# Expert merge in four 32-column strips, in a (head, token of a quarter) layout, with VectorE making the merge weights

## The chip, the cores and the metric

One core of one Trainium2 chip. The metric is the device time of one execution in microseconds. The kernel before took 1320.61 us, the median of 3 runs (1315.15 to 1321.42).

## The reference, cut to what matters

32 tiles of 128 tokens by 256 features pass through a gated attention-like block and then a feed-forward block. The change touches the expert part of the second:

```python
q = hidden_states @ Wq.T                              # 4 heads, two halves of 64
sim = einsum('pbthn,hkpn->pbthk', q, keys)            # 128 keys for each half and head
sx, ix = top_k(sim[0], 8); sy, iy = top_k(sim[1], 8)
all_scores  = sx[..., :, None] + sy[..., None, :]     # 64 pairs for each head
all_indices = ix[..., :, None] * 128 + iy[..., None, :]
scores, pk = top_k(all_scores, 8)                     # 8 experts for each head
down, up = down_embed[indices], up_embed[indices]     # 4096 experts; indices clamp
w = silu(einsum('btd,bthkd->bthk', hidden_states, down)) * softmax(scores)
experts_states = einsum('bthk,bthkd->btd', w, up)
out = mlp(hidden_states) + experts_states             # hidden 1024, gated with silu
```

`hidden_states` is the layer-normed token. Each token has 4 x 8 = 32 expert rows; an index from 4095 up means the last row of the table.

## The kernel before, in words

The kernel handles 27 of the 32 tiles by gathering expert rows ("gathered" tiles, the list `G`) and 5 by products with the whole table ("dense" tiles, `DT`). All work is laid out by hand in 27 windows, one for each gathered tile, each of 8 segments (`GROUPS`), and all five engines run through the same windows and segments in their own program order. Tables at the top (`NORM_AT`, `SIMS_AT`, `RAISE_AT` and so on) place the steps of the dense tiles; `attending` places the attention steps of later tiles. Window c computes tile c's experts, and beside them the norm, key scores and indices of tile c + 1.

In the layout of before, a partition is a token. For a gathered tile:

- `norm_h` (VectorE, segment 0) makes the normed tile `h` (two buffers) and, at line 560, the dot of every token with the last table row, column 0 of `dots`. `turn_h` (TensorE, L1025) transposes it and ScalarE copies it to `ht_g`.
- `sims` (TensorE, segment 1, L1033): four matmuls, 128 tokens x 512 keys, f32, into two banks `ps_sim`. Here `wk_sb` is the product of the query weights and the keys, 8 blocks (half, head) of 128 columns.
- `key_tops`, `pair_tops`, `decode` and `weights` (VectorE, segments 2 to 5) find the 8 best keys of each block, the 8 best pairs of each head, the 32 indices `idx` and the softmax weights `pv`.
- GpSimd gathers slot by slot (L454): one indirect DMA brings for each of the 128 partitions the table row (down and up, 512 floats) that `idx` names. Four slots make a group, and a ring of 6 groups holds them. GpSimd waits for `rows_used` before it reuses a place. Rows past the table's end but one are left as they are.
- `dot` (VectorE, L703) multiplies the tile with the down half of each slot's row and sums. After a group's four dots ScalarE takes SiLU (`silu_dots`, L878), and VectorE multiplies with `pv` (`weigh`, L713), issued after the first dot of the next group.
- `diags` (ScalarE, L886) makes four 128x128 diagonal matrices, identity times a column of `w`, and one more, `diag_last`, for the last row. `diag` has 3 buffers. In a segment it stands ahead of other ScalarE work and of `silu_dots` of the current group.
- `experts` (TensorE, L1069, two segments after the group's own) multiplies each diagonal with the up half of the rows into `ps_g`. The MLP's down products (L1055) go into the same bank. `finish` (VectorE, L730) adds it to the tile.

SP issues the loads of `x` and `ctx` (L375, L376), the table blocks (L391, L400) and the stores (L381), each after a wait on its source, in program order. Line 1045 is the MLP's up product, L1098 and L1107 the dense tiles' score and raise products, L929 their SiLU.

Of the kernel before, what the change touches and what calls it, by code (L numbers as in the profile page):

```python
# [14 lines left out]
P = 128  # L15
TOPK = 8
# [66 lines left out]
def gated_block(nc, x, ctx, attn_w, cols, wq, keys_t, table, last_row, wg_t, wu_t, wd_t,  # L83
# [18 lines left out]
    DIAGS = 3  # L102
    QUAD = 32
    HALF_T = QUAD // 2
    assert GROUPS == 8 and SLOTS == QUAD and XS == QUAD
# [89 lines left out]
    with ExitStack() as stack:  # L195
# [9 lines left out]
        attn_sb = sb("attn_sb", [P, 4, P])  # L205
# [14 lines left out]
        wp_attn, wg_attn, wt_attn, wz_attn = (attn_sb[:, k, :] for k in range(4))  # L220
# [5 lines left out]
        h = sb("h", [P, 2, D])  # L226
# [4 lines left out]
        pv = sb("pv", [P, 2, SLOTS + 1])  # L231
        dots = sb("dots", [P, 2, SLOTS + 1])
        silu = sb("silu", [P, 2, SLOTS + 1])
        w = sb("w", [P, 2, SLOTS + 1])
# [20 lines left out]
        onehot = sb("onehot", [P, NH2 * TOPK, TOPK], BF16)  # L255
        picked = sb("picked", [P, NH2 * TOPK, TOPK], BF16)
# [8 lines left out]
        diag = sb("diag", [P, DIAGS, GS, P])  # L265
        diag_last = sb("diag_last", [P, P])
# [13 lines left out]

        wq_sb = weight_t[0:KN, 0:NH2 * D].rearrange("p (a b) -> p a b", b=D)
# [58 lines left out]
        diag_ready = sem("diag_ready")  # L340
# [30 lines left out]
        def _(sp):  # L371
# [32 lines left out]
            sp.dma_start(attn_sb[:, :, :], attn_w).then_inc(attn_loaded, 16)  # L404
# [35 lines left out]
        def _(pool):  # L440
# [19 lines left out]
        def _(dve):  # L460
# [89 lines left out]
            def norm_h(n):  # L550
# [4 lines left out]
                else:  # L555
                    dve.tensor_scalar(h[:, n.i % 2, :], x1_of(n), mean, rstd, ALU.subtract,
                                      ALU.mult).then_inc(h_ready, 1)
                    dve.wait_ge(h_ready, n.i + 1)

                    ffn_chain.did(dve.tensor_tensor_reduce(products[:, 0, :], h[:, n.i % 2, :], last_sb[:, 0:D], 1.0, 0.0, ALU.mult,  # L560
                                                           ALU.add, dots[:, n.i % 2, 0:1]))

            def sim(ph):
                return ps_sim[ph // HEADS][:, NKEYS * (ph % HEADS):NKEYS * (ph % HEADS + 1)]

            def key_tops(n):
# [4 lines left out]
                for ph in range(NH2):  # L571
                    made = dve.max(top_of[n.dense][:, ph, :], sim(ph))  # L572
                ffn_chain.did(made)
                ffn_chain.settle_apart()
                for ph in range(NH2):
                    made = dve.max_index(top_ix_of[n.dense][:, ph, :], top_of[n.dense][:, ph, :], sim(ph))  # L576
                    if ph % HEADS == HEADS - 1:
                        made.then_inc(s_taken[ph // HEADS], 1)
# [20 lines left out]
            def key_numbers(n):  # L599
# [13 lines left out]
                ffn_chain.did(dve.tensor_tensor(picked[:, :, :].rearrange("p (f k) a -> p f k a", k=TOPK),  # L613
# [4 lines left out]
                ffn_chain.did(dve.tensor_reduce(key_no[:, :], picked[:, :, :], AX_X, ALU.add))  # L618
# [18 lines left out]

            def weights(n):
# [5 lines left out]
                ffn_chain.did(dve.scalar_tensor_tensor(out=pv[:, n.i % 2, 1:SLOTS + 1], in0=idx[:, n.i % 2, :],  # L644
                                                   scalar=float(LAST), in1=prob[:, :], op0=ALU.is_lt, op1=ALU.mult))
                ffn_chain.settle()
                ffn_chain.did(dve.tensor_reduce(pv[:, n.i % 2, 0:1], clamped[:, :], AX_X, ALU.add))
# [595 lines left out]
```

## Time and profile before

| | |
|---|---|
| runs, median (lowest to highest) | 1320.61 us (1315.15 to 1321.42) |
| profiled execution: its own time | 1321.23 us |
| its span, first to last instruction | 1319.4 us |
| mean granted TensorE clock, share of full speed | 0.972 |
| TensorE busy / weight loads | 1146.1 us (87%) / 971.2 us (74%) |
| VectorE busy | 992.5 us (75%) |
| ScalarE busy | 563.5 us (43%) |
| GpSimd busy | 919.9 us (70%) |
| DMA, mean | 77 GB/s |

Busy shares are means over stages with different limits. An f32 matmul of the program shows as two records, each with a weight load of its own, and a record's end is modelled: those that follow each other overlap in the rows. "Idle before, releaser" tells how long an engine stood still ahead of a group, and what ended it. "issue" is time in which an engine waited for nothing that the profile shows.

### The profile page before, as it was taken

Reading aid. Unit: us, or ns where it says so; the run is one execution under the profiler, and the core shown is the slowest. Engines: PE = TensorE matmul, PEld = TensorE weight load, DVE = VectorE, ACT = ScalarE, POOL = GpSimd, SP = SyncE. Lnnn points to the kernel's source line nnn. Section 1 sums busy time; section 2 is a strip of 40 time slices with the busy share of each in tenths; the row PEclk is TensorE's granted clock in tenths of the full one; section 3 lists DMA queues with packets and bytes.
Section 4 is the critical chain, followed back from the end, with each engine's and each line's share of the span. In section 5 each row is a group of like instructions: output and inputs, shape, how many; then the busy total and the mean of one; then the engine's idle time right before and its main releaser. Section 6 shows DMA issues by size and latency. Waiting matters only on the chain. (4 is left out here: it accounts for less than half of the span.)

```text
span 1319.4 us, 22839 instructions
## 1 busy us (share of the span) xinstructions
PE 1146.1 (87%) x6360; PEld 971.2 (74%) x6360; DVE 992.5 (75%) x5131; ACT 563.5 (43%) x1505; POOL 919.9 (70%) x876
## 2 busy tenths in 40 slices
PE   5487878899888889988888998889889997988998
PEld 4275577788767778877678887768878776877887
DVE  5877886778788867877877876897787688777653
ACT  1253344544334464433545443444643434454343
POOL 3677566677766776776677677667767766676774
PEclk9699899999999999999999999999999999999999
DMA  4333222133322122432222232322223232112232
GB/s 163 103 98 92 65 76 61 52 96 94 115 55 59 51 61 72 115 95 68 59 56 53 74 108 78 88 66 52 60 69 110 76 88 64 44 44 55 81 96 68
DMA packets 109727, 101.52 MB, mean 77 GB/s; under 512 B 47596, under 2 KB 84588, under 8 KB 109152
## 3 DMA queue, kind: packets, MB, share of 16 engines
q0 software_dynamic: 69120, 57.72, 17.3%
q1 hardware_dynamic: 40048, 42.21, 10.1%
q8 instruction: 50, 0.82, 0.3%
q14 instruction: 77, 0.63, 0.2%
q10 hardware_dynamic: 432, 0.14, 0.0%
HBM read 264.64 MB, written 4.19 MB: 204 GB/s over the span
## 5 line engine op out<-in xcount | busy, mean ns | idle before, releaser
L454 POOL DMA_INDIRECT rows<-in_table,idx x864 | 907.1, 1050 | 387.1 <-issue 264.4
L1069 PE MATMUL ps_g<-rows,diag 128*128 128x256 f32 x1728 | 427.4, 392 | 54.2 <-ACT diag L886 54.2
L886 ACT ACTIVATE diag<-consts_sb,w 128x128 f32<-128x128 f32 x864 | 275.4, 389 | 405.0 <-DVE w L713 404.9
L1069 PEld LDWEIGHTS ps_g<-rows,diag 128*128 128x128 f32 x1728 | 327.9, 196 | 123.8 <-ACT diag L886 69.2
L703 DVE CUSTOM_DVE_ANT_0 products<-h,rows 128x256 f32<-128x256 f32 x864 | 347.2, 418 | 23.1 <-DMA rows<-in_table,idx 17.4
L1033 PE MATMUL ps_sim<-wk_sb,ht_g 128*128 128x512 f32 x216 | 106.1, 637 | 22.4 <-ACT ht_g L867 11.2
L1045 PE MATMUL ps_u<-ht_g,wu_sb 128*128 128x128 f32 x864 | 110.7, 283 | 14.5 <-DVE mlp_m L721 14.5
L1045 PEld LDWEIGHTS ps_u<-ht_g,wu_sb 128*128 128x128 f32 x864 | 105.2, 199 | 15.5 <-DVE mlp_m L721 15.5
L1045 PE MATMUL ps_a<-ht_g,wg_sb 128*128 128x128 f32 x864 | 106.4, 276 | 0.0
L1045 PEld LDWEIGHTS ps_a<-ht_g,wg_sb 128*128 128x128 f32 x864 | 103.8, 192 | 2.0
L1055 PE MATMUL ps_g<-wd_sb,mlp_m 128*128 128x256 f32 x432 | 102.9, 381 | 0.0
L1033 PEld LDWEIGHTS ps_sim<-wk_sb,ht_g 128*128 128x128 f32 x216 | 41.5, 203 | 69.2 <-issue 51.5
L878 ACT ACTIVATE silu<-dots 128x5 f32<-128x5 f32 (+1 forms) x216 | 43.5, 201 | 107.1 <-DVE dots L703 104.4
L1055 PEld LDWEIGHTS ps_g<-wd_sb,mlp_m 128*128 128x128 f32 x432 | 81.3, 190 | 10.6
L713 DVE TENSOR_TENSOR w<-silu,pv 128x5 f32<-128x5 f32 (+1 forms) x216 | 35.2, 163 | 63.6 <-ACT silu L878 63.2
L1098 PE MATMUL ps_sim<-ht_d,down_t 128*128 128x128 f32 x640 | 78.6, 276 | 0.0
L1098 PEld LDWEIGHTS ps_sim<-ht_d,down_t 128*128 128x128 f32 x640 | 76.1, 192 | 1.0
L1107 PE MATMUL ps_d<-up_sb,weight_t 128*128 128x256 f32 x320 | 74.6, 381 | 0.0
L703 DVE DVE_READ_ACCUMULATOR2_ANT dots<- 128x1 f32 x864 | 71.2, 82 | 0.0
L469 DVE SCALAR_TENSOR_TENSOR sc<-sc 128x1 f32<-128x1 f32 x288 | 63.3, 220 | 8.9
L1107 PEld LDWEIGHTS ps_d<-up_sb,weight_t 128*128 128x128 f32 x320 | 60.2, 190 | 7.9
L576 DVE FIND_INDEX8 top_ix_g<-top_g,ps_sim 128x8 uint16<-128x128 f32 x216 | 58.0, 291 | 0.0
(139 smaller groups left out, 1386.0 us busy)
## 6 DMA issues: line engine op xcount, KB each, us to landing
up_sb<-in_table SPq DMA_DIRECT2D x48, 512.0 KB
rows<-in_table,idx POOLq DMA_INDIRECT x864
x_sb<-in_x SPq DMA_DIRECT2D x32, 128.0 KB, 2.3
ctx_sb<-in_ctx SPq DMA_DIRECT2D x32, 128.0 KB, 2.9
out_y<-o_sb SPq DMA_DIRECT2D x32, 128.0 KB
wg_sb<-in_wg_t SPq DMA_DIRECT2D x1, 1024.0 KB, 8.7
wu_sb<-in_wu_t SPq DMA_DIRECT2D x1, 1024.0 KB, 10.6
wd_sb<-in_wd_t SPq DMA_DIRECT2D x1, 1024.0 KB, 12.6
```

The source lines that it names most:

```text
L454: pool.indirect_dma_start(rows[:, GS * (n % RING) + j, :], None, table, bass.IndirectOffsetOnAxis(ap=idx[:, c.i % 2, GS * g + j:GS * g + j ...
L469: chain.did(dve.scalar_tensor_tensor(out=scratch, in0=y, scalar=y, in1=hv, op0=ALU.mult, op1=ALU.mult))
L576: made = dve.max_index(top_ix_of[n.dense][:, ph, :], top_of[n.dense][:, ph, :], sim(ph))
L703: made = dve.tensor_tensor_reduce(products[:, s % GS, :], h[:, c.i % 2, :], rows[:, GS * (n % RING) + s % GS, 0:D], 1.0, 0.0, ALU.mult, AL ...
L878: act.activation(silu[:, c.i % 2, a:b], dots[:, c.i % 2, a:b], ACT.Silu).then_inc(silu_ready, 1)
L886: made = act.activation(diag[:, n % DIAGS, j - 1, :] if j else diag_last[:, :], ident, ACT.Copy, scale=w[:, c.i % 2, GS * g + j:GS * g + j ...
L1033: made = pe.matmul(ps_sim[f][:, :], ht_of(n)[:, kt, :], wk_sb[:, kt, 512 * f:512 * (f + 1)], start=(kt == 0), stop=(kt == KT - 1))
L1045: made = pe.matmul(of[:, P * q:P * (q + 1)], weights_[:, kt, cols_], ht_of(n)[:, kt, :], start=(kt == 0), stop=(kt == KT - 1))
L1055: made = pe.matmul((ps_d if n.dense else ps_g)[:, 0:D], mlp_m[:, gates[key] % 2, P * q:P * (q + 1)], wd_sb[:, HC * hf + q, :], start=(n.de ...
L1069: made = pe.matmul(ps_g[:, 0:D], diag[:, n % DIAGS, j - 1, :] if j else diag_last[:, :], up, start=(s == 0), stop=(s == SLOTS))
L1098: made = pe.matmul(of[:, P * j:P * (j + 1)], down_t[:, kt, row:row + P], ht_of(d)[:, kt, :], start=(kt == 0), stop=(kt == KT - 1))
L1107: made = pe.matmul(ps_d[:, 0:D], weight_t[:, P * (XC * k + j):P * (XC * k + j + 1)], up_sb[:, k % 2, j, :], start=False, stop=(k == BLOCKS ...
```

## The change

A partition of a gathered tile's expert work is no longer a token. The tile's tokens are cut into four quarters of 32; partition 32 * head + t works for one head and for token t of each of the four quarters. Where an array had 4 heads along the free axis, it now has 4 quarters. Dense tiles keep the old layout.

- Key scores: 4 matmuls of 128 weight columns and 512 moving columns become 32 of 32 weight columns and 256 moving columns, one for each (bank, quarter, half of the features, head). Each writes a strip of 32 partitions, and neighbours in the order write different strips.
- SP copies the normed tile `h` with its last-row dot (one more column) into `h_quarters`, 16 transfers of 32 partitions for each tile, in two buffers. `h` now has one buffer, and `norm_h` waits for the copies of the tile before and for its transpose.
- A group is one rank k for the four quarters. The dots read `h_quarters`, and the gather takes column 8 * quarter + k of `idx`.
- The weights of the last row are four (one for each quarter), with a SiLU of their own.
- `diags` and its 891 ScalarE activations go. VectorE's `merges` makes all four merge matrices of a group in one product: a stacked 32x32 identity [128, 32] times four columns of `w`, 128x4x32. For the first group of a tile it makes `merge_last` too.
- `experts`: four matmuls with 32 weight columns, 128 partitions deep, each into its own 32-partition strip of `ps_g`; the last row takes four instead of one.
- `onehot` and `picked` move into `pair_sum`; the weights of two setup products move into `weight_t`.

```diff
@@ buffers
-        h = sb("h", [P, 2, D])
+        h = sb("h", [P, D + 1])
+        h_quarters = sb("h_quarters", [P, 2, QUARTERS, D + 1])
-        onehot = sb("onehot", [P, NH2 * TOPK, TOPK], BF16)
-        picked = sb("picked", [P, NH2 * TOPK, TOPK], BF16)
+        onehot = pair_sum[:, :, :, :].rearrange("p h a b -> p (h a b)").bitcast(BF16).rearrange("p (f a) -> p f a", a=TOPK)
-        diag = sb("diag", [P, DIAGS, GS, P])
-        diag_last = sb("diag_last", [P, P])
+        ident_quad = sb("ident_quad", [P, QUAD])
+        merge = sb("merge", [P, DIAGS, GS, QUAD])
+        merge_last = sb("merge_last", [P, QUARTERS, QUAD])
@@ SP
+            def load_quarters(n):
+
+                sp.wait_ge(h_ready, n.i + 1)
+                sp.wait_ge(last_dotted, n.i + 1)
+                need(sp, dots_ready, GROUPS * (n.i - 1))
+                for q in range(QUARTERS):
+                    for hd in range(HEADS):
+                        sp.dma_start(h_quarters[QUAD * hd:QUAD * (hd + 1), n.i % 2, q, :],
+                                     h[QUAD * q:QUAD * (q + 1), :]).then_inc(quarters_landed[n.i % 2], 16)
...
             load_down(0)
             load_down(1)
+            load_quarters(G[0])
             for win in range(windows + 1):
                 for seg in range(GROUPS):
+                    if seg == 1 and win + 1 < windows:
+                        load_quarters(G[win + 1])
@@ GpSimd
-                            bass.IndirectOffsetOnAxis(ap=idx[:, c.i % 2, GS * g + j:GS * g + j + 1], axis=0),
+                            bass.IndirectOffsetOnAxis(ap=idx[:, c.i % 2, TOPK * j + g:TOPK * j + g + 1], axis=0),
@@ VectorE, norm_h
+                    if n.i > 0:
+                        dve.wait_ge(quarters_landed[(n.i - 1) % 2], QUARTERS_LANDED * ((n.i - 1) // 2 + 1))
+                        dve.wait_ge(a_ready, a_fill["turn", False, n.i - 1] + 1)
@@ VectorE, dot
                     if s == 0:
-                        dve.wait_ge(ffn_steps, ffn_chain.n)
+                        dve.wait_ge(last_dotted, min(c.i + 2, gathered_tiles))
+                        dve.wait_ge(quarters_landed[c.i % 2], QUARTERS_LANDED * (c.i // 2 + 1))
...
+                made = dve.tensor_tensor_reduce(products[:, s % GS, :], h_quarters[:, c.i % 2, s % GS, 0:D],
+                                                rows[:, GS * (n % RING) + s % GS, 0:D], 1.0, 0.0, ALU.mult, ALU.add,
+                                                dots[:, c.i % 2, s:s + 1])
@@ VectorE, new
+            def merges(n):
+
+                c, g = G[n // GROUPS], n % GROUPS
+                dve.wait_ge(w_ready, n + 1)
+                need(dve, rows_used, n + 1 - DIAGS)
+                if g == 0:
+                    dve.tensor_tensor(merge_last[:, :, :], ident_quad[:, :].unsqueeze(1).broadcast_to([P, QUARTERS, QUAD]),
+                                      w[:, c.i % 2, 0:QUARTERS].unsqueeze(2).broadcast_to([P, QUARTERS, QUAD]),
+                                      ALU.mult).then_inc(merge_ready, 1)
+                cols_ = slice(QUARTERS + GS * g, QUARTERS + GS * (g + 1))
+                dve.tensor_tensor(merge[:, n % DIAGS, :, :], ident_quad[:, :].unsqueeze(1).broadcast_to([P, GS, QUAD]),
+                                  w[:, c.i % 2, cols_].unsqueeze(2).broadcast_to([P, GS, QUAD]),
+                                  ALU.mult).then_inc(merge_ready, 1)
...
                         if self.s % GS == 0 and n >= 0:
                             weigh(n)
+                        if self.s % GS == 1 and n >= 0:
+                            merges(n)
@@ ScalarE
-            def diags(n):
-                c, g = G[n // GROUPS], n % GROUPS
-                act.wait_ge(w_ready, n + 1)
-
-                need(act, rows_used, n + 1 - DIAGS)
-                for j in range(0 if g == 0 else 1, GS + 1):
-                    made = act.activation(diag[:, n % DIAGS, j - 1, :] if j else diag_last[:, :], ident, ACT.Copy,
-                                          scale=w[:, c.i % 2, GS * g + j:GS * g + j + 1])
-                made.then_inc(diag_ready, 1)
...
-                    if group > 0:
-                        diags(group - 1)
@@ TensorE, sims
+                        for q in (2 * f, 2 * f + 1):
+                            for kt in range(KT):
+                                keys_of = wk_sb[:, kt, :].rearrange("p (f h k) -> p h f k", f=2, k=NKEYS)
+                                for hd in range(HEADS):
+                                    to = ps_sim[f][QUAD * hd:QUAD * (hd + 1), 2 * NKEYS * (q % 2):2 * NKEYS * (q % 2 + 1)]
+                                    made = pe.matmul(to.rearrange("p (f k) -> p f k", k=NKEYS),
+                                                     ht_of(n)[:, kt, QUAD * q:QUAD * (q + 1)], keys_of[:, hd, :, :],
+                                                     start=(kt == 0), stop=(kt == KT - 1))
@@ TensorE, experts
-                for j in range(0 if g == 0 else 1, GS + 1):
-                    s = GS * g + j
-                    up = last_sb[:, D:2 * D] if s == 0 else rows[:, GS * (n % RING) + j - 1, D:2 * D]
-                    made = pe.matmul(ps_g[:, 0:D], diag[:, n % DIAGS, j - 1, :] if j else diag_last[:, :], up,
-                                     start=(s == 0), stop=(s == SLOTS))
+                    for q in range(QUARTERS):
+                        pe.matmul(ps_g[QUAD * q:QUAD * (q + 1), 0:D], merge_last[:, q, :], last_sb[:, D:2 * D],
+                                  start=True, stop=False)
+                for q in range(QUARTERS):
+                    made = pe.matmul(ps_g[QUAD * q:QUAD * (q + 1), 0:D], merge[:, n % DIAGS, q, :],
+                                     rows[:, GS * (n % RING) + q, D:2 * D], start=False, stop=(g == GROUPS - 1))
```

## Rows read from the trace of the kernel before

**Rows 1.** Page: span, busy shares of the engines, a load's time to landing.

```profile
span 1319.4 us, 22839 instructions
...
PE 1146.1 (87%) x6360; PEld 971.2 (74%) x6360; DVE 992.5 (75%) x5131; ACT 563.5 (43%) x1505; POOL 919.9 (70%) x876
...
x_sb<-in_x SPq DMA_DIRECT2D x32, 128.0 KB, 2.3
```

**Rows 2.** Groups by line, with busy us, mean ns | idle before, releasers.

```profile
L454 POOL DMA_INDIRECT rows<-in_table,idx x864 | 907.1, 1050 | 387.1 <-issue 264.4 <-PE ps_g L1069 105.1 <-DVE idx L623 17.7
L1069 PE MATMUL ps_g<-rows,diag 128*128 128x256 f32 x1728 | 427.4, 392 | 54.2 <-ACT diag L886 54.2
L703 DVE CUSTOM_DVE_ANT_0 products<-h,rows 128x256 f32<-128x256 f32 x864 | 347.2, 418 | 23.1 <-DMA rows<-in_table,idx 17.4 <-DVE dots L560 1.0 <-PE ps_p L1017 0.5
...
L703 DVE DVE_READ_ACCUMULATOR2_ANT dots<- 128x1 f32 x864 | 71.2, 82 | 0.0
```

**Rows 3.** Windows: busy us of each engine (instructions), granted clock, DMA share, GB/s.

```profile
136.00:185.00 49.00, 39.06 (x210) 31.23 (x209) 39.12 (x212) 22.65 (x58) 30.46 (x30) 0.93 0.26 72
525.00:573.00 48.00, 46.97 (x266) 40.74 (x265) 40.32 (x209) 20.11 (x59) 37.33 (x36) 1.00 0.35 96
1253.00:1302.00 49.00, 47.29 (x310) 43.74 (x309) 23.57 (x114) 21.58 (x63) 38.02 (x37) 1.00 0.34 96
```

**Rows 4.** Waits: who waited for whom, us in total, times, longest.

```profile
ACT diag L886 <- DVE w L713: 404.9, 163, 9.2
...
DVE w L713 <- ACT silu L878: 63.2, 45, 3.9
...
PE ps_g L1069 <- ACT diag L886: 55.9, 45, 2.8
...
DVE products L703 <- DMA rows<-in_table,idx: 17.4, 6, 4.7
```

**Rows 5.** Line 454, the gathers: duration min, median, max, first and last start.

```profile
L454 POOL DMA_INDIRECT rows<-in_table,idx x864: 992/998/2026, 36.7 to 1306.7; - x173
```

**Rows 6.** Timeline of TensorE (PE) and its weight loads (PEld), 1210.8 to 1211.4 us.

```profile
1211.15 0.59 PE L1069 MATMUL ps_g<-rows,diag 128*128 128x256 f32 x2
...
1210.83 0.30 PEld L1069 LDWEIGHTS ps_g<-rows,diag 128*128 128x128 f32 x2 [1.87 <-ACT diag L886]
...
1211.15 0.19 PEld L1069 LDWEIGHTS ps_g<-rows,diag 128*128 128x128 f32 x1
```

**Rows 7.** The chain that ended last: start us, us, what.

```profile
1239.37 3.44 PE ps_sim L1033 x8
1242.80 1.74 PE ps_g L1069 x8
```

**Rows 8.** Groups by line, VectorE: a product of 128x256 and one of 128x32.

```profile
L582 DVE TENSOR_TENSOR pair_sum<-top_g 128x256 f32<-128x256 f32 x27 | 11.3, 419 | 0.0
...
L634 DVE TENSOR_TENSOR prob<-expo_g,exp_inv 128x32 f32<-128x32 f32 x27 | 5.0, 187 | 0.0
```

**Rows 9.** Timeline, 554 to 557 us: start us, us, engine, line, operation, idle before.

```profile
554.53 0.99 POOL L454 DMA_INDIRECT rows<-in_table,idx  x1 [0.30 <-issue]
...
556.01 0.60 ACT L929 ACTIVATE scored<-ps_sim 128x512 f32<-128x512 f32 x1 [0.92 <-PE ps_sim L1098]
556.50 0.20 ACT L878 ACTIVATE silu<-dots 128x4 f32<-128x4 f32 x1
...
556.93 1.28 ACT L886 ACTIVATE diag<-consts_sb,w 128x128 f32<-128x128 f32 x4 [0.23 <-DVE w L713]
```

**Rows 10.** Timeline of SP's queue and of VectorE, 41 to 50 us.

```profile
41.04 0.43 SPq L376 DMA_DIRECT2D ctx_sb<-in_ctx  x1
41.51 0.98 SPq L391 DMA_DIRECT2D up_sb<-in_table  x2
...
49.28 0.42 DVE L556 TENSOR_SCALAR h<-x_g,mv,sc 128x256 f32<-128x256 f32 x1
```

More of the change, by code:

```diff
@@ L219, in gated_block @@
         group_mean = consts_sb[:, 1, :]
-        wp_attn, wg_attn, wt_attn, wz_attn = (attn_sb[:, k, :] for k in range(4))
+        wp_attn, wg_attn = (attn_sb[:, k, :] for k in range(2))
         x_sb = sb("x_sb", [P, 2, D])
@@ L230, in gated_block @@
         idx = sb("idx", [P, 2, SLOTS], I32)
[L231 to L234, printed above, removed]
+        pv = sb("pv", [P, 2, QUARTERS + SLOTS])
+        dots = sb("dots", [P, 2, SLOTS])
+        silu = sb("silu", [P, 2, QUARTERS + SLOTS])
+        w = sb("w", [P, 2, QUARTERS + SLOTS])
         o_sb = sb("o_sb", [P, 2, D])
@@ L279, in gated_block @@
         key_count = o_sb[:, 1, 0:NKEYS].bitcast(I32)
+        wt_attn, wz_attn = (weight_t[:, 3072 + P * k:3072 + P * (k + 1)] for k in range(2))
         wq_sb = weight_t[0:KN, 0:NH2 * D].rearrange("p (a b) -> p a b", b=D)
@@ L555, in norm_h, with sim @@
                 else:
-                    dve.tensor_scalar(h[:, n.i % 2, :], x1_of(n), mean, rstd, ALU.subtract,
+                    if n.i > 0:
+                        dve.wait_ge(quarters_landed[(n.i - 1) % 2], QUARTERS_LANDED * ((n.i - 1) // 2 + 1))
+                        dve.wait_ge(a_ready, a_fill["turn", False, n.i - 1] + 1)
+                    dve.tensor_scalar(h[:, 0:D], x1_of(n), mean, rstd, ALU.subtract,
                                       ALU.mult).then_inc(h_ready, 1)
                     dve.wait_ge(h_ready, n.i + 1)
[L560 to L564, printed above, removed]
+                    dve.tensor_tensor_reduce(products[:, 0, :], h[:, 0:D], last_sb[:, 0:D], 1.0, 0.0, ALU.mult,
+                                             ALU.add, h[:, D:D + 1]).then_inc(last_dotted, 1)
+            def sim(n, ph):
+                if n.dense:
+                    return ps_sim[ph // HEADS][:, NKEYS * (ph % HEADS):NKEYS * (ph % HEADS + 1)]
+                place = 2 * (ph % QUARTERS) + ph // QUARTERS
+                return ps_sim[place // 4][:, NKEYS * (place % 4):NKEYS * (place % 4 + 1)]
             def key_tops(n):
@@ L571, in key_tops @@
                 for ph in range(NH2):
-                    made = dve.max(top_of[n.dense][:, ph, :], sim(ph))
+                    made = dve.max(top_of[n.dense][:, ph, :], sim(n, ph))
                 ffn_chain.did(made)
                 ffn_chain.settle_apart()
[L575 to L578, printed above, removed]
+                by_bank = range(NH2) if n.dense else (0, 4, 1, 5, 2, 6, 3, 7)
+                for k, ph in enumerate(by_bank):
+                    made = dve.max_index(top_ix_of[n.dense][:, ph, :], top_of[n.dense][:, ph, :], sim(n, ph))
+                    if k % HEADS == HEADS - 1:
+                        made.then_inc(s_taken[k // HEADS], 1)
             def pair_tops(n):
@@ L843, in _ @@
             weigh(GROUPS * gathered_tiles - 1)
+            merges(GROUPS * gathered_tiles - 1)
             finish(DT[-1])
@@ L1031, in sims @@
                     need(pe, s_taken[f], s_fill[f]["sims", n.dense, n.i])
-                    for kt in range(KT):
-                        made = pe.matmul(ps_sim[f][:, :], ht_of(n)[:, kt, :], wk_sb[:, kt, 512 * f:512 * (f + 1)],
-                                         start=(kt == 0), stop=(kt == KT - 1))
+                    if n.dense:
+                        for kt in range(KT):
+                            made = pe.matmul(ps_sim[f][:, :], ht_of(n)[:, kt, :], wk_sb[:, kt, 512 * f:512 * (f + 1)],
+                                             start=(kt == 0), stop=(kt == KT - 1))
+                    else:
+                        for q in (2 * f, 2 * f + 1):
+                            for kt in range(KT):
+                                keys_of = wk_sb[:, kt, :].rearrange("p (f h k) -> p h f k", f=2, k=NKEYS)
[3 more added lines that the diff above has]
+                                                     ht_of(n)[:, kt, QUAD * q:QUAD * (q + 1)], keys_of[:, hd, :, :],
+                                                     start=(kt == 0), stop=(kt == KT - 1))
                     made.then_inc(s_ready[f], 1)
```

56 lines of the change are left out of this document (36 added, 20 removed).

## The prediction

> **What bounds the kernel now.** I read the page's busy shares first, then the groups by line, the windows, the waits, and last the timeline of single bursts. The shares [rows 1] show no full engine, but two near it. TensorE is busy 87% of the span. GpSimd shows 70%, yet its gathers cannot follow each other at once: a gather is 1.05 us [rows 2] with 0.30 us of issue ahead of it [rows 9]. 864 of them make 907 + 259 = 1166 us, 88% of the span. The windows [rows 3] show what that means. At 136 to 185 us TensorE works 39 of 49 us and 30 gathers go out: neither is full, and both wait for results that pass from engine to engine. At 525 to 573 us TensorE is at 47 of 48 us. In the last full slice both are full, TensorE 47 of 49 us, with 37 gathers, all that GpSimd can issue.
>
> The waits [rows 4] tell what the rest is. TensorE waits 55.9 us for ScalarE's diagonals in 45 places, and GpSimd waits 105.1 us for TensorE to free the ring [rows 2]. VectorE waits 63.2 us for SiLU results. ScalarE sits 404.9 us waiting for VectorE's weights: it has time to spare. So work taken from ScalarE is worth only the latency within TensorE's 55.9 us and VectorE's 63.2 us. What the change does to TensorE decides.
>
> **TensorE's part.** In each of the 27 windows, narrow matmuls take the place of 8 groups of 4 wide ones, of one for the last row, and of 4 for the key scores. A group's 4 take 1.74 us and the key scores 3.44 us [rows 7]: with 0.43 for the last row, 8 x 1.74 + 0.43 + 3.44 = 17.8 us a window. The narrow ones have 32 output columns and 256 moving columns: 8 x 4 for the groups, 4 for the last row, and 2 x 2 x 2 x 4 = 32 for the key scores, 68 in all. A matmul of 256 moving columns costs 2 x 0.216 = 0.432 us on the whole array; no row says that 32 weight columns stream faster. So everything hangs on how far neighbouring strips run beside each other. With a price p for each, TensorE breaks even at 17.8 / 68 = 0.26 us.
>
> No narrow matmul is in the trace. The bounds: none beside another, p = 0.432; all four strips together, p = 0.432 / 4 = 0.108. The inside of a wide burst tells which way it leans. Each f32 matmul is two halves with a weight load each (8 records for 4 matmuls [rows 7]). In the burst that began at 1210.83 us the second half starts at 1211.15, the third 0.21 us later, when the second has streamed; and the third's weight load starts at 1211.15 too, with the second half and not before [rows 6]. The order is kept. If that holds with strips, the second half of strip j waits for its own first half, nothing overtakes it, and only the next strip's first half runs beside it. A matmul then costs one half, 0.216 us, and a burst one half more at its end. There are 9 bursts a window: (68 + 9) x 0.216 = 16.6 us. A burst's first two weight loads begin 0.11 us apart for 128 columns (two in 0.30 us, one being 0.19 [rows 6]). A quarter of that, 0.027 us, may show once for each matmul: 1.8 us more, 18.5 us. I take 18.5, since in the rows a load starts only with a matmul half. **TensorE: +0.7 us a window, +19 us.** The low end is -32 us (loads hidden); the ends of p are the first two rivals.
>
> Each burst also changes the array from whole to strips and back, 18 times a window. No row shows such a change. The bounds are 0 and one emptying of the array, which is what a matmul half's record has beyond the distance to the next: 392 - 216 = 176 ns [rows 2]. That makes 18 x 27 x 0.176 = 86 us. I take 0, because bursts of different lines follow each other without a gap in the chain [rows 7], and give the 86 us a rival of its own. The Trainium skill speaks for that rival: TensorEngine Tiling (Array Packing), Key Properties, says that changing the tiling mode drains the engine, while changing only the tile does not.
>
> **VectorE's part.** It gets one product of 128x128 for each group and one for each last row: 243. A 128x256 product took 0.419 us and a 128x32 one 0.187 [rows 8], so 128x128 is about 0.187 + 96 x 0.00104 = 0.287 us, 70 us in all. VectorE is busy 992.5 of 1319.4 us [rows 1], so about three quarters should fall in time that it waits anyway: I take 17 us, bounds 0 and 70. The product's own wait is for the merge of the group three back. TensorE does that two segments ahead, some 12 us, so it costs nothing; were TensorE late, the dots queued behind it would stand, and with them SiLU. The in-place picking and the strided weights change no size: 0.
>
> **ScalarE's part.** 864 + 27 copies go, 27 small SiLUs come. Four copies held a group 1.28 us [rows 9]; now it is ready after one dot, 0.42 + 0.08 us [rows 2], and the product: 0.79 us. That is 0.5 us off each of 45 waits, 22 us, and up to all 55.9 where copies had queued behind other work. I take -28. VectorE's 63.2 us for SiLU fall less: the SiLU at 556.50 us stands behind `scored`, which waits for TensorE, and not behind a diagonal [rows 9]. I take -10, bounds 0 and -40.
>
> **SP's part.** Each gathered tile gets 16 transfers of 32 rows within SBUF. Issues follow each other by 0.47 us [rows 10]: 7.5 us a window, on a queue that mostly waits. Behind them stand the loads of x and ctx, needed a window later, the output, whose buffer is double, and the dense tile's blocks, two steps ahead: 0. The next window's first dot comes some 40 us later: 0. The 13,824 packets of 1,028 B may slow the gathers' landing. Dots waited 17.4 us for rows in all [rows 4]: I take 0, at most 17. At the start it shows. The quarters of tile 0 stand behind the second table block, whose issue ends at 42.5 us; 16 issues end at 50.0 and land 2.3 us later [rows 1], at 52.3, while `h` of tile 1, now single and waiting for them, is written at 49.28 [rows 10]. **+3 us.** The tail gains 0.5 us at the last weights and 0.5 at the last merge: -1.
>
> **The sum**, against the profiled execution's 1321.2 us, 0.6 above the median of the runs: +19 + 17 - 28 - 10 + 3 - 1 = 0, so 1321 us. That is no change; some 0.5% is what a measurement of this kernel can tell.
>
> **Rivals.** 1. *All four strips together* (p = 0.108). TensorE does a window's part in 68 x 0.108 = 7.3 us, 10.5 less, 283 in all. The gathers then bound: first at 36.7 us [rows 5], 1166 us for 864, 17.7 for indices [rows 2], 12.7 after the last, 3 for the start: 1237 us. 
> 2. *The strips do not overlap* (p = 0.432), the one that ends slower. Its place is TensorE, 68 x 0.432 = 29.4 us a window, 11.6 more, 313 us: 1321 + 313 - 38 = 1596 us. It decides from p = 0.26 up. For it: no row shows two matmuls side by side. Against: the outputs differ.
> 3. *The array empties at each change*, with halves in order: 1321 + 86 = 1407 us. For and against as above.
> 4. *VectorE becomes the bound.* The strips are cheap, but VectorE's 992.5 + 70 us of work stay, and of its 327 idle us all but some 100 for TensorE and ScalarE: 1290 us. For it: it runs dots, chains and now products in order. Against: in [rows 3] it is never the fullest.
>
> **Chances.** Halves in order, no emptying 0.38; four together 0.29; no overlap 0.14; emptying 0.10; VectorE 0.09. The likeliest's own range is 1275 to 1370, from its bounds: below, loads hidden and half the remaining waits gone; above, most of the product's 70 us shown. The whole range reaches down to 1215 for the first rival and up to 1410 for the third; the second is left out. Faster by over 0.5%: 0.29 + 0.09 + a quarter of 0.38 = 0.47. Within 0.5%: 0.13. Slower: 0.16 + 0.14 + 0.10 = 0.40.
>
> **What would show it.** Right: about 0.24 us for each narrow matmul, a group near 1.2 us, the key scores near 8 us. A group in 0.45 us would show the first rival, in 1.73 us the second, a gap of 0.18 us at each end of a burst the third. The idle time ahead of the merges should fall from 55.9 us below 30, the product be near 0.29 us, and `h` of tile 1 come 3 us later. I am wrong if the gathers keep 1.35 us apart through the middle windows, or if VectorE's busy share goes over 85%.

## The result

The changed kernel took 1262.33 us, the median of 4 runs (1260.45 to 1264.63), beside 1321.01 us before (the median with a fourth run): a ratio of 0.9566, 95% interval 0.9534 to 0.9598. It is 4.4% faster, some 58 us. The forecast was 1321 us, no change, and the range of its likeliest case, 1275 to 1370 us, lies above what was measured. The first rival, all four strips together at 1237 us, is the nearest case.

The page after (span, then busy shares):

```profile
span 1260.5 us, 26081 instructions
...
PE 988.4 (78%) x8034; PEld 739.6 (59%) x8034; DVE 1036.4 (82%) x5375; ACT 300.7 (24%) x641; POOL 918.3 (73%) x876
```

The groups by line after, the answers to [rows 2], with the products, the key scores and one MLP group:

```profile
L476 POOL DMA_INDIRECT rows<-in_table,idx x864 | 905.5, 1048 | 332.8 <-issue 274.1 <-PE ps_g L1128 33.0 <-DVE idx L652 25.7
...
L1128 PE MATMUL ps_g<-rows,merge 128*32 128x256 f32 x1728 | 147.4, 413 | 82.8 <-DVE merge L764 79.7 <-issue 2.9
L1103 PEld LDWEIGHTS ps_a<-ht_g,wg_sb 128*128 128x128 f32 x864 | 125.3, 229 | 14.8 <-issue 13.7
L1103 PE MATMUL ps_a<-ht_g,wg_sb 128*128 128x128 f32 x864 | 133.7, 319 | 0.0
...
L1090 PE MATMUL ps_sim<-wk_sb,ht_g 128*32 128x256 f32 x1728 | 112.3, 418 | 11.9 <-ACT scored L980 7.0 <-ACT ht_g L925 3.2 <-ACT weight_t L973 1.7
...
L764 DVE TENSOR_TENSOR merge<-ident_quad,w 128x128 f32<-128x128 f32 x216 | 62.0, 287 | 0.0
```

The experts' records have the length of before, 0.41 us for 0.39, and their number, 1728. Yet the engine is busy 147.4 us with them, where it was 427.4 [rows 2]: they lie side by side. The key scores have eight times the records of before and about the same busy time (112.3 us; before 106.1 on the whole array).

Where did the 58 us come from? GpSimd's account shows it. Its gathers and issue time are the same to 10 us, but its waits for a free place in the ring fell from 105.1 to 33.0 us. Those for indices rose from 17.7 to 25.7 [rows 2]. That is 64 us less in all.

Here is TensorE after around one group (start us, us, what), and below it parts of the same stretch alone, with the weight loads (PEld):

```profile
742.66 0.59 PE L1050 MATMUL ps_gz<-ctx_sb,wzt_sb 128*128 128x256 f32 x2
743.09 0.59 PE L1056 MATMUL ps_p<-xn,attn_sb 128*128 128x256 f32 x2
743.62 0.64 PE L1125 MATMUL ps_g<-last_sb,merge_last 128*32 128x256 f32 x8
744.08 0.61 PE L1128 MATMUL ps_g<-rows,merge 128*32 128x256 f32 x8
...
744.08 0.40 PE L1128 MATMUL ps_g<-rows,merge 128*32 128x256 f32 x4
744.08 0.13 PEld L1128 LDWEIGHTS ps_g<-rows,merge 128*32 128x32 f32 x4
...
744.29 0.40 PE L1128 MATMUL ps_g<-rows,merge 128*32 128x256 f32 x4
744.62 0.70 PE L1166 MATMUL ps_d<-up_sb,weight_t 128*128 128x256 f32 x2
...
742.88 0.41 PEld L1056 LDWEIGHTS ps_p<-xn,attn_sb 128*128 128x128 f32 x2
743.62 0.16 PEld L1125 LDWEIGHTS ps_g<-last_sb,merge_last 128*32 128x32 f32 x8 [0.33 <-issue]
...
744.62 0.30 PEld L1166 LDWEIGHTS ps_d<-up_sb,weight_t 128*128 128x128 f32 x2 [0.41 <-issue]
```

Four halves start within 0.02 us (4 records of 0.38 us in 0.40 us), the other four follow as one pack: 8 halves in 0.61 us, where the wide burst took 1.74 us [rows 7]. The next work, L1166 on the whole array, starts at 744.62 us. The group holds TensorE for 0.54 us from start to start, 0.43 of it the two halves.

A change of the array shows too. From one whole-array line to the next (L1050 to L1056, 742.66 to 743.09) two halves take 0.43 us. From L1056 to the first narrow ones they take 0.53 (743.09 to 743.62). On the way back L1166 starts 0.31 us after the last narrow half (744.31 to 744.62), where 0.22 is the distance of two halves. So each change adds 0.09 us. Of the 199 changes from strips back to the whole array in this trace 165 have just this distance, 0.31 us, and none is shorter. The weight loads bear on why the wide work behind it starts slowly: L1056's first load begins 0.21 us ahead of its matmul, while the loads behind a change begin with their matmul and not before (743.62 and 744.62 us). The second half of L1166 then starts 0.32 us after the first (0.70 - 0.38), 0.10 later than usual.

Three windows after; [rows 3] has the first two before the change:

```profile
136.00:185.00 49.00, 35.15 (x280) 25.06 (x277) 43.49 (x240) 12.78 (x26) 30.87 (x30) 0.86 0.29 84
525.00:573.00 48.00, 41.60 (x330) 31.36 (x329) 43.29 (x240) 8.67 (x22) 37.33 (x36) 0.93 0.44 125
816.00:865.00 49.00, 40.09 (x298) 29.23 (x297) 45.41 (x238) 10.33 (x21) 35.07 (x34) 0.79 0.29 79
```

The third column of busy times is VectorE, now the fullest of the engines in all three: 43 to 45 of 48 or 49 us. The first and the third window prepare a dense tile's indices, and there the gathers (fifth column) come at 30 and 34 a slice. In the middle one 36 go out, about all that GpSimd can. The granted clock is lower than before in both windows that [rows 3] has too (0.86 for 0.93, 0.93 for 1.00).

Waits after, the answers to [rows 4]:

```profile
PE ps_g L1128 <- DVE merge L764: 79.7, 53, 3.8
...
DVE products L738 <- DMA rows<-in_table,idx: 37.1, 15, 6.1
...
POOL rows L476 <- PE ps_g L1128: 33.0, 38, 4.2
...
POOL rows L476 <- DVE idx L652: 25.7, 7, 6.9
...
DVE w L751 <- ACT silu L938: 21.5, 15, 3.2
```

### The profile page after: what moved, and what is told of

It reads as the page before. It is cut to its first block and busy times, and to the rows that moved or that the text cites. A ratio compares the mean times of both kernels' runs of the same rounds, so it can differ in the third digit from the quotient of the medians.

```text
span 1260.5 us, 26081 instructions
## 1 busy us (share of the span) xinstructions
PE 988.4 (78%) x8034; PEld 739.6 (59%) x8034; DVE 1036.4 (82%) x5375; ACT 300.7 (24%) x641; POOL 918.3 (73%) x876
## 3 DMA queue, kind: packets, MB, share of 16 engines
q0 software_dynamic: 69120, 57.72, 17.7%
## 5 line engine op out<-in xcount | busy, mean ns | idle before, releaser
L738 DVE CUSTOM_DVE_ANT_0 products<-h_quarters,rows 128x256 f32<-128x256 f32 x864 | 352.1, 418 | 41.9 <-DMA rows<-in_table,idx 37.1
L1128 PE MATMUL ps_g<-rows,merge 128*32 128x256 f32 x1728 | 147.4, 413 | 82.8 <-DVE merge L764 79.7
L938 ACT ACTIVATE silu<-dots 128x4 f32<-128x4 f32 x216 | 44.0, 204 | 542.1 <-DVE dots L738 524.6
L1103 PEld LDWEIGHTS ps_a<-ht_g,wg_sb 128*128 128x128 f32 x864 | 125.3, 229 | 14.8 <-issue 13.7
L1103 PE MATMUL ps_a<-ht_g,wg_sb 128*128 128x128 f32 x864 | 133.7, 319 | 0.0
L1103 PE MATMUL ps_u<-ht_g,wu_sb 128*128 128x128 f32 x864 | 114.5, 289 | 11.5 <-DVE mlp_m L773 11.5
L1090 PE MATMUL ps_sim<-wk_sb,ht_g 128*32 128x256 f32 x1728 | 112.3, 418 | 11.9 <-ACT scored L980 7.0
L1128 PEld LDWEIGHTS ps_g<-rows,merge 128*32 128x32 f32 x1728 | 42.1, 112 | 132.8 <-DVE merge L764 101.9
L1103 PEld LDWEIGHTS ps_u<-ht_g,wu_sb 128*128 128x128 f32 x864 | 109.8, 206 | 12.9 <-DVE mlp_m L773 12.9
L1090 PEld LDWEIGHTS ps_sim<-wk_sb,ht_g 128*32 128x32 f32 x1728 | 62.7, 120 | 53.8 <-issue 25.1
L1166 PE MATMUL ps_d<-up_sb,weight_t 128*128 128x256 f32 x320 | 87.2, 426 | 0.0
L1166 PEld LDWEIGHTS ps_d<-up_sb,weight_t 128*128 128x128 f32 x320 | 66.0, 214 | 17.7 <-issue 6.9
L491 DVE SCALAR_TENSOR_TENSOR sc<-sc 128x1 f32<-128x1 f32 x288 | 63.9, 222 | 8.9
L764 DVE TENSOR_TENSOR merge<-ident_quad,w 128x128 f32<-128x128 f32 x216 | 62.0, 287 | 0.0
L493 DVE SCALAR_TENSOR_TENSOR sc<-sc 128x1 f32<-128x1 f32 x288 | 46.8, 163 | 9.2
```

What stands on the lines that cost most here:

```text
L491: chain.did(dve.scalar_tensor_tensor(out=scratch, in0=y, scalar=y, in1=hv, op0=ALU.mult, op1=ALU.mult))
L493: chain.did(dve.scalar_tensor_tensor(out=y, in0=scratch, scalar=1.5, in1=y, op0=ALU.subtract, op1=ALU.mult))
L738: made = dve.tensor_tensor_reduce(products[:, s % GS, :], h_quarters[:, c.i % 2, s % GS, 0:D], rows[:, GS * (n % RING) + s % GS, 0:D], 1.0 ...
L764: dve.tensor_tensor(merge[:, n % DIAGS, :, :], ident_quad[:, :].unsqueeze(1).broadcast_to([P, GS, QUAD]), w[:, c.i % 2, cols_].unsqueeze(2 ...
L1090: made = pe.matmul(to.rearrange("p (f k) -> p f k", k=NKEYS), ht_of(n)[:, kt, QUAD * q:QUAD * (q + 1)], keys_of[:, hd, :, :], start=(kt == ...
L1103: made = pe.matmul(of[:, P * q:P * (q + 1)], weights_[:, kt, cols_], ht_of(n)[:, kt, :], start=(kt == 0), stop=(kt == KT - 1))
```

## The experiments

Each ratio is to the kernel before on the same chip. The intervals are of 95%.

| kernel | median us | ratio | interval |
|---|---|---|---|
| the change | 1262.33 | 0.9566 | 0.9534 to 0.9598 |
| wide_experts | 1302.83 | 0.9872 | 0.9845 to 0.9900 |
| before_short | 1272.49 | 0.9632 | 0.9611 to 0.9653 |
| scalar_merges | 1255.93 | 0.9498 | 0.9473 to 0.9524 |
| before_vector_diags | 1333.06 | 1.0100 | 1.0075 to 1.0125 |
| wide_scalar | 1318.54 | 0.9991 | 0.9977 to 1.0005 |
| double_product | 1288.76 | 0.9759 | 0.9708 to 0.9809 |
| three_gathers | 1236.72 | 0.9350 | 0.9308 to 0.9391 |
| early_quarters | 1258.12 | 0.9521 | 0.9505 to 0.9537 |
| scalar_early | 1249.71 | 0.9458 | 0.9440 to 0.9475 |
| scalar_warm | 1261.06 | 0.9547 | 0.9519 to 0.9575 |
| strip_pairs | 1261.24, one run | | |
| strip_fours | 1349.93, one run | | |

**The strips undone for the experts (wide_experts).**

```diff
-                    made = pe.matmul(ps_g[QUAD * q:QUAD * (q + 1), 0:D], merge[:, n % DIAGS, q, :],
+                    made = pe.matmul(ps_g[:, 0:D], merge[:, n % DIAGS, :, :].rearrange("p q t -> p (q t)"),
```

> The changed kernel, but the experts' matmuls take all four blocks of the merge matrices (128 weight columns) and write all of ps_g, so no strips there; each quarter's rows are also merged with the other quarters' weights, which changes the output but no other instruction. Theory S (the gain is TensorE's work, strips run side by side): a group goes from some 0.55 us back to 1.73 us and a last row from 0.46 to 1.73, 216 x 1.18 + 27 x 1.27 = 289 us more on TensorE; the time goes back to 1320 to 1350 us. Theory L (the gain is the latency of ScalarE's copies that went): within 5 us of 1262.

It took 1302.83 us: 40 of the 58 us go. Theory S has its sign, but the price was half of what it gave, and 18 us of the gain stayed. The page and the experts' group:

```profile
PE 1165.7 (90%) x8034; PEld 1009.3 (78%) x8034; DVE 1039.3 (80%) x5375; ACT 299.9 (23%) x641; POOL 918.5 (71%) x876
```

```profile
L1128 PE MATMUL ps_g<-rows,merge 128*128 128x256 f32 x1728 | 418.2, 386 | 18.9 <-DVE merge L764 18.9
```

The experts alone are busy 271 us more than after (418.2 - 147.4), and the last rows' matmuls 35 (53.1 for 18.4), yet TensorE as a whole only 177 us more. The granted clock of the span is the larger reason: 0.976 here, 0.901 after. With less to do TensorE stands at its lower level (1.2 GHz) for longer: 197 us of its busy time after, 39 us here, by the clock's records in the two traces. As that work goes at half speed, an estimate of the price is half of the difference, 79 us. Its other work takes longer: a record of the MLP's L1103 lasts 319 ns after and 276 here in the mean, while at the full clock its median is 275 ns in both. The changes of the array take a part as well: 200 narrow bursts after, 27 here.

**The gathered experts' matmuls shortened in the kernel before (before_short).**

```diff
-                    up = last_sb[:, D:2 * D] if s == 0 else rows[:, GS * (n % RING) + j - 1, D:2 * D]
+                    up = last_sb[:, D:2 * D] if s == 0 else rows[:, GS * (n % RING) + j - 1, D:D + CUT]
```

> The kernel before, but the 864 experts' matmuls stream 64 of their 256 columns, so three quarters of the gathered experts' output is left out; everything else stays, ScalarE's diagonals too. It takes 864 x 0.324 = 280 us off TensorE, about what the strips take. Theory S: 1245 to 1275 us. Theory L: 1310 to 1321, since the copies still stand ahead of each merge.

1272.49 us, within theory S. With all of ScalarE's copies in place, 48 us go when TensorE's work goes. The 280 us were too many, though: the busy time of these records fell by 188 us only, from 427.4 [rows 2] to

```profile
L1070 PE MATMUL ps_g<-rows,diag 128*128 128x64 f32 x1728 | 239.6, 285 | 97.7 <-ACT diag L887 97.5
L1070 PEld LDWEIGHTS ps_g<-rows,diag 128*128 128x128 f32 x1728 | 233.9, 205 | 133.7 <-ACT diag L887 115.3 <-issue 14.6
```

Each half of 64 columns still has a weight load of 128 columns ahead of it, and the two groups have nearly the same busy time: here the load sets the pace.

**The merge matrices on ScalarE, in the new layout (scalar_merges).**

```diff
+                for q in range(GS):
+                    at = QUARTERS + GS * g + q
+                    made = act.activation(merge[:, n % DIAGS, q, :], ident_quad[:, :], ACT.Copy, scale=w[:, c.i % 2, at:at + 1])
+                made.then_inc(merge_ready, 1)
...
+                    if group > 0:
+                        merges(group - 1)
```

VectorE's `merges` goes.

> The changed kernel, but ScalarE makes the four 128x32 merge matrices of a group in four copies, placed where the diagonals were, and VectorE makes none. Theory S: 1250 to 1275 us, the strips stay. Theory L: 1300 or more, the copies are back in the path (four of about 0.24 us). Theory V (VectorE bounds some windows of the changed kernel, it is 94% busy at 379 to 428 us): its 70 us less make it faster than 1262, some 1240 to 1255.

1255.93 us: some 6 us faster than the change. Theory L falls. The time lies in the span of S and just above that of V, with V's sign. The half of the change that its name ends with costs time once the strips are there. A copy of 128x32 took 309 ns, not the 240 of the expectation:

```profile
L937 ACT ACTIVATE merge<-ident_quad,w 128x32 f32<-128x32 f32 x864 | 206.2, 309 | 432.8 <-DVE w L751 431.7 <-PE ps_g L1130 1.1
```

TensorE waits longer for it (102.6 us for 79.7), and this latency costs less than the product's place on VectorE.

**VectorE's product alone, in the kernel before (before_vector_diags).**

```diff
+                dve.tensor_tensor(diag[:, n % DIAGS, :, :], ident.unsqueeze(1).broadcast_to([P, GS, P]),
+                                  w[:, c.i % 2, 1 + GS * g:1 + GS * (g + 1)].unsqueeze(2).broadcast_to([P, GS, P]),
+                                  ALU.mult).then_inc(diag_ready, 1)
```

> The kernel before, but VectorE makes the four diagonals of a group in one product of 128x512 (about 0.69 us; 157 us in all with the last rows) and ScalarE none: that part of the change alone. Theory S: no gain, 1315 to 1370 us, since TensorE's work stays and VectorE's grows. Theory L: 1262 to 1300.

1333.06 us, 1.0% slower, as theory S had it; theory L falls. In the old layout a product is 128x512 and took 0.684 us. Without the layout that part does not pay.

**Neither part, the layout alone (wide_scalar).** The edits of wide_experts and scalar_merges together.

> The new layout with neither of the two other parts: experts' matmuls over the whole array as in wide_experts (the other quarters' weights enter the output too), and ScalarE making the merge matrices. What stands then against the kernel before is the layout, its copies and strips for the key scores. wide_experts was 1302.8 us. If its 18 us on the kernel before came from the copies leaving ScalarE: 1315 to 1330. If they came from the layout (shorter copies, four strips of key scores): 1295 to 1305.

1318.54 us, no change against before. So the quarters, their copies and the strips of the key scores, all together, neither cost nor give anything that can be measured; a gain and a cost inside may cancel. (This kernel also makes the last rows with four wide matmuls in place of one, 53.7 us busy for 17.9 before.) And nearly all of the 18 us of wide_experts came from the merge matrices going from ScalarE to VectorE (1318.5 to 1302.8). The four kernels in the new layout form a square. Strips for the experts: 63 us with ScalarE's merges (1318.5 to 1255.9), 40 us with VectorE's (1302.8 to 1262.3). VectorE's merges: 16 us faster with wide matmuls, 6 us slower with strips.

**How strips overlap (strip_pairs, strip_fours).** The key scores' loops in another order; the work is the same.

```diff
@@ strip_pairs
-                            for kt in range(KT):
-                                keys_of = wk_sb[:, kt, :].rearrange("p (f h k) -> p h f k", f=2, k=NKEYS)
-                                for hd in range(HEADS):
+                            for hd in range(HEADS):
+                                for kt in range(KT):
+                                    keys_of = wk_sb[:, kt, :].rearrange("p (f h k) -> p h f k", f=2, k=NKEYS)
@@ strip_fours
-                        for q in (2 * f, 2 * f + 1):
-                            for kt in range(KT):
-                                keys_of = wk_sb[:, kt, :].rearrange("p (f h k) -> p h f k", f=2, k=NKEYS)
-                                for hd in range(HEADS):
+                        for hd in range(HEADS):
+                            for q in (2 * f, 2 * f + 1):
+                                for kt in range(KT):
+                                    keys_of = wk_sb[:, kt, :].rearrange("p (f h k) -> p h f k", f=2, k=NKEYS)
```

> The changed kernel, but in the key scores the two feature halves of one strip stand next to each other (strip 0, strip 0, strip 1, ...) in place of four strips in turn: four halves in a row are of one strip. Theory Q (each strip has a queue of its own, deep enough): the 64 records start in four-wide packs still, the key scores take near 3.5 us. Theory O (program order holds and only the alternation of strips in the order lets them overlap): only neighbours overlap; with two matmuls of one strip in a row a pack of four strips takes 4 x 0.86 less what the neighbours share: 8 us or more for the key scores.

> The changed kernel, but in the key scores all four matmuls of a strip within a bank stand next to each other: eight halves in a row are of one strip. Theory Q with a deep queue: near 3.5 us still. Theory Q with a shallow queue: between 3.5 and 13.8. Theory O: near 12 us, neighbours share only the ends.

The key scores of one window in the changed kernel's timeline, the whole burst, its first pack and that pack's weight loads:

```profile
556.71 3.66 PE L1090 MATMUL ps_sim<-wk_sb,ht_g 128*32 128x256 f32 x64 [0.78 <-ACT scored L980]
...
556.71 0.42 PE L1090 MATMUL ps_sim<-wk_sb,ht_g 128*32 128x256 f32 x4 [0.78 <-ACT scored L980]
...
556.68 0.19 PEld L1090 LDWEIGHTS ps_sim<-wk_sb,ht_g 128*32 128x32 f32 x8 [0.94 <-issue]
```

The same in strip_pairs:

```profile
554.67 3.72 PE L1090 MATMUL ps_sim<-wk_sb,ht_g 128*32 128x256 f32 x64 [0.78 <-ACT scored L980]
...
554.67 0.45 PE L1090 MATMUL ps_sim<-wk_sb,ht_g 128*32 128x256 f32 x4 [0.78 <-ACT scored L980]
```

And in strip_fours, its first four halves, two starts after them, and the burst's end with the next group's merges between:

```profile
598.92 1.02 PE L1090 MATMUL ps_sim<-wk_sb,ht_g 128*32 128x256 f32 x4 [0.78 <-ACT scored L980]
...
599.78 0.41 PE L1090 MATMUL ps_sim<-wk_sb,ht_g 128*32 128x256 f32 x2
...
606.04 0.42 PE L1128 MATMUL ps_g<-rows,merge 128*32 128x256 f32 x3
606.25 0.38 PE L1090 MATMUL ps_sim<-wk_sb,ht_g 128*32 128x256 f32 x1
606.28 0.39 PE L1128 MATMUL ps_g<-rows,merge 128*32 128x256 f32 x3
606.47 0.59 PE L1090 MATMUL ps_sim<-wk_sb,ht_g 128*32 128x256 f32 x2
```

Theory O falls. In strip_pairs the program puts four halves of one strip in a row, and yet four halves start within 0.07 us (4 records in 0.45 us), which must be of four strips, since halves of one strip follow by 0.216 us. With eight halves of a strip in a row, its first four run alone, one after another (1.02 us), and at 599.78 us the fifth starts together with another. That is Theory Q with a queue of a certain depth: one half running and three waiting of the same strip do not hold up the next strip, a fifth does. The rows do not name the strips; this is read from the program's order and the starts. The last rows show directly that order does not hold across strips: the next group's merges (L1128), which stand behind all key scores in the program, start at 606.04 us, ahead of the last three records of key scores. The burst takes 3.28 us from its first start to its last in the change (556.71 to 556.71 + 3.66 - 0.38), 3.34 us in strip_pairs and 7.76 us in strip_fours.

Those 4.5 us, 27 times, are 121 us of TensorE, and they cost 88 us (1349.9, one run, for 1262.3). The wide experts' 271 us, 177 of TensorE's busy time as a whole, cost 40. So the same time is dearer by far in the key scores. Little of it comes by way of the indices, which the key scores lead to: GpSimd's waits for them rose only from 25.7 to 35.6 us. Those for the ring rose from 33.0 to 108.8, which fits merges that stand behind a long burst and free the ring late. No run separates this further.

**What bounds after (double_product, three_gathers).** In the first, VectorE makes each group's product twice, once into a spare tile. In the second:

```diff
-                    for j in range(GS):
+                    for j in range(GS - 1):
```

> The changed kernel, but VectorE makes each group's product twice, the first into a spare tile: 62 us more on VectorE and nothing else. If VectorE's work is hidden as the prediction had it (a quarter shows): +15 us, 1277. Theory V (VectorE bounds the windows with a dense tile's indices): +5 to +12 there, up to 30 in all. Theory G (gathers bound throughout): within 4 us of 1262.

> The changed kernel, but the gather of the fourth slot of each group is left out, so that slot's rows stay zero and its experts are missing from the output; dots, weights and merges are as before. It takes 216 x 1.35 = 290 us off GpSimd. Theory G (GpSimd bounds the changed kernel): 1170 to 1230 us, where VectorE (1036 us of work and its waits) takes over. Theory V: VectorE already bounds, 1245 or more.

The doubled product cost 26 us for 62, 0.43 us for each us added, near the upper end of theory V and more than the quarter that the prediction took; theory G falls. The missing gathers gave 26 us for some 290: 1236.7 us, above theory G's range and below theory V's, nearer to V. GpSimd then stands waiting:

```profile
POOL rows L476 <- PE ps_g L1128: 208.8, 79, 10.3
...
POOL rows L476 <- DVE idx L652: 124.9, 23, 8.7
```

The changed kernel has no one bound. In most windows without a dense tile's indices the gathers go out as fast as GpSimd can issue them; in the others VectorE is the fullest engine. Without a quarter of the gathers only 26 us go, so the rest is bound nearly as closely. That it is VectorE's order of work is an inference from its busy share and from double_product; TensorE, busy 80% of the span of three_gathers, is not ruled out there.

**The start (early_quarters, scalar_early).**

```diff
+            load_quarters(G[0])
             load(by_at[3])
             load_down(0)
             load_down(1)
-            load_quarters(G[0])
```

> The changed kernel, but SP issues the first tile's 16 quarter copies ahead of the third x/ctx load and of the two table blocks, so they no longer hold up the norm of tile 1. That write of h waited 5.3 us for them (53.84 us against 49.28 before the change). If the start is on the path: 1257 to 1259 us, 4 to 5 less. If the gathers' ring hides it: no change, 1262.

> The earlier quarter copies together with ScalarE making the merge matrices (1255.9 us alone). If both gains add: 1250 to 1253 us. If both only shift the same wait for tile 1's indices: 1255.

The write of `h` for tile 1, at 49.28 us before [rows 10], in the changed kernel, and the 16 copies on SP's queue that it waits for:

```profile
53.84 0.49 DVE L581 TENSOR_SCALAR h<-x_g,mv,sc 128x256 f32<-128x256 f32 x1 [5.28 <-DMA h_quarters<-h]
```

```profile
41.96 10.39 SPq L397 DMA_DIRECT2D h_quarters<-h  x16
```

In early_quarters it was written at 49.49 us, and the kernel took 1258.12 us: 4 us, as expected, though the two intervals still meet (0.9505 to 0.9537 and 0.9534 to 0.9598). Together with ScalarE's merges it makes 1249.71 us, the fastest version: a ratio of 0.9458, 1% under the change. The two gains add (4 and 6 us alone, 13 together), with 0.3 us below the expected 1250 to 1253.

**More work for the clock (scalar_warm).**

```diff
+                if g > 0:
+                    pe.wait_ge(rows_cleared, RING + 1)
+                    for _ in range(1):
+                        pe.matmul(ps_g[:, 0:D], nothing[:, :], last_sb[:, D:2 * D], start=False, stop=False)
```

> The version before this one, with one more matmul of 128x128 by 256 columns ahead of TensorE's wait for each merge but the first of a tile: its weights are zero, it adds nothing to the output and 189 x 0.43 = 81 us of work, mostly into time in which TensorE waits. The granted clock stood at 0.90 to 0.92 with strips and at 0.97 before. If the lower clock costs more than the matmuls: the clock goes to 0.95 or more and the time to 1235 to 1248. If not: 1255 to 1285.

The clock went from 0.911 to 0.939 only, and the time from 1249.7 to 1261.1 us, within the second range. The added matmuls cost more than the clock gave back.

## Why the prediction was wrong

- **The step that failed** is the one under TensorE's part: "The order is kept. If that holds with strips, ... nothing overtakes it". It was read from a burst on the whole array, where every half needs the whole array, so that order and availability cannot be told apart. With strips each one keeps its own order: four first halves start together, then four second halves. The price of a narrow matmul was 0.54 / 4 = 0.135 us, near the lower end 0.108, not 0.24, and 0.18 with the changes of the array on both sides, (0.54 + 0.09 + 0.10) / 4. Against the 0.26 us of break-even the sign followed.
- **The term for TensorE** was +19 us. By the same windows it is 17.8 before against 8 x 0.54 + 0.46 + 3.49 = 8.3 us after (0.46 from 743.62 to 744.08, 3.49 a burst of key scores with its last half, 3.28 + 0.21): -9.5 us, -257 in all. That still leaves out 0.09 us ahead of each burst and 0.10 in the wide work behind it. With 200 bursts this gives back 39 us, so about -218 at the full clock. Busy time fell by 158 only, as TensorE did 197 us of its work at the lower clock, 56 before.
- **The first rival's size.** Its 1237 us (its terms add up to 1236) came short of 1262 because it let all waits for the ring go and took the indices' as they were. 33.0 and 25.7 us stayed, where it had 0 and 17.7, 41 us more. Some 17 us came back elsewhere: gathers and issues took 1157 us in place of 1166, the end 10 us in place of 12.7, and the start's 3 us are part of the waits for indices (they are 16.3 in early_quarters). double_product shows why waits stayed: VectorE is in the way too, the fourth rival's mechanism. The gathers did keep 1.3 us apart in most middle windows (36 to 38 in 48 or 49 us), one of the prediction's two signs of being wrong; the other did not come, VectorE's busy share is 82%. The rule of the Trainium skill, TensorE: Matmul & The Clock Gate, Part 3, for packs of tiles, one matmul's length and about 4 ns for each further tile, agrees with this trace in the main: the four halves above start within 20 ns, 7 ns a strip.
- **The changes of the array** (third rival, 86 us) were taken at 0, and they are in the trace: 0.09 us at each, half of the 0.176 that the rival took, and 0.10 more in the wide work behind. There are some 400 changes, not 486, as some bursts adjoin: 37 us for the changes and 21 for the late second halves. How much of that ends up in the kernel's time no run tells. The Trainium skill's rule in TensorEngine Tiling (Array Packing), Key Properties, that changing the mode drains the engine, agrees with this trace: between strips the next loads and halves follow without a gap, at a change both wait. Whether the 0.09 us are a draining or the late weight load, no run tells apart.
- **VectorE's product.** Its size was right (0.287 us). Its price was not: 17 us was taken, 26 us is what a second one cost. Its wait for the merge three groups back shows in no row.
- **ScalarE's relief** was taken at -28 and -10 us. The waits ahead of the merges rose to 79.7 us in place of falling below 30, as TensorE now arrives early and waits for VectorE. The wait for SiLU fell from 63.2 to 21.5. Where TensorE is loaded as before, product and relief together gave 16 us (1318.5 to 1302.8); -28 - 10 + 17 = -21 was near that. Beside strips the sign turned.
- **The start** was +3 us and was 4.6 (53.84 for 49.28): 16 issues took 10.4 us, not 7.5.
- **SP in the middle** cost nothing that shows in wide_scalar, which has all of the new layout. VectorE's waits for rows rose from 17.4 to 37.1 us, but not for the copies' packets: in wide_scalar, with the same copies, they were 14.7, and in before_short, which has none, 34.9.

## What to carry to other kernels

When a matmul needs only 32 output columns, write neighbours in the program to different 32-partition strips of PSUM and keep any one strip to four halves (two f32 matmuls) in a row; four then run in the time of one. Put narrow work together, as each change between strips and the whole array costs 0.09 us and the wide work behind it 0.10 more (743 to 745 us above). Do not infer what independent parts of an engine will do from a trace in which each instruction uses all of it: give both cases a price and look for the break-even point, as the sign may lie between them. And once the loaded engine is relieved, ask again where the small work should live: here ScalarE was the better place for it with strips, VectorE without.

## What was unexpected of the hardware

- A strip's queue, as far as the key scores show it: one half running and three waiting of one strip let the next strip's start, a fifth holds it (599.78 us, after four halves alone).
- Changing between strips and the whole array adds 0.09 us each way (0.31 us from the last narrow half to the next wide one, 165 of 199 times), and the weights behind a change are loaded with their matmul, not ahead of it.
- TensorE's granted clock fell from 0.972 to 0.901 of full speed when its work went down, and took back part of the gain: at the lower level TensorE was busy 197 us, 56 before. More empty work to keep it up did not pay (0.939, 11 us slower).
- A matmul half of 64 moving columns behind a load of 128 weight columns goes at the load's pace (239.6 and 233.9 us busy for 1728).
- Issues of the 32-partition copies took 10.39 us for 16 on SP's queue, 0.65 us each, where the loads ahead of them follow by 0.47.
